# Two half-FFNs around an attention layer: the transposed input stays in PSUM, and b3 is added at other times

## What was changed

1. In phase 2 the transposes of a row's four chunks go to four PSUM banks and stay there; `experts_out` accumulates its six matmuls onto them. The two matmuls with the identity that put xt_hi and xt_lo into the job's bank are left out in phase 2. `hidden` has two banks there instead of four, and W two.
2. The order within a row of phase 2 is another: one chunk of t1 and one pair of `hidden` after each O.
3. GpSimd's additions of b3 in phase 2 wait for a point in each quarter of a row. In phase 0 they wait for the last tile's norm instead of the first's.

```diff
+        late_x_bank = banks[4:6] + banks[2:4]
+        def x_bank(f, c):
+            return late_x_bank[c] if is_late(f) else t_bank[c % 2]
+        def h_bank(f, c, k):
+            return in_bank[k] if is_late(f) else in_bank[(PAIR * c + k) % 4]
+        def late_bank(f, name):
+            return x_bank(f, int(name[1])) if name[0] == "O" else o_bank[int(name[1]) % 2]
...
             def t1(f, c, after_row, after_ffn):
-                if c >= 2:
+                if after_ffn:
+                    pe.wait_ge(s_obf, job_late(f - 1, f"O{c}") + 1)
+                elif is_late(f):
+                    pe.wait_ge(s_ina, IN_JOBS * B)
+                    pe.wait_ge(s_obf, late_base)
+                elif c >= 2:
                     pe.wait_ge(s_xtl, KC * f + c - 1)
...
             def hidden(f, c, after_row):
...
-                    if j >= 4:
+                    if is_late(f):
+                        pe.wait_ge(s_ina, IN_JOBS * B)
+                        pe.wait_ge(s_gelu, H_JOBS * f + j - 1)
+                    elif j >= 4:
...
             def experts_out(f, c, job, bank, first=False):
...
-                if not first:
-                    bank_free(job)
-                pe.matmul(bank[:], ident_r[:], use["xt_hi"][:, c, :], start=True, stop=False)
-                pe.matmul(bank[:], ident_r[:], use["xt_lo"][:, c, :], start=False, stop=False)
+                if not is_late(f):
+                    if not first:
+                        bank_free(job)
+                    pe.matmul(bank[:], ident_r[:], use["xt_hi"][:, c, :], start=True, stop=False)
+                    pe.matmul(bank[:], ident_r[:], use["xt_lo"][:, c, :], start=False, stop=False)
...
             for f in range(B, 2 * B):                    # TensorE
                 for c in range(KC):
                     if f > B:
-                        w3_tile(f - 1, c, job, bank_of(job))
-                    experts_out(f, c, job, bank_of(job))
+                        w3_tile(f - 1, c, job_late(f - 1, f"W{c}"), late_bank(f - 1, f"W{c}"))
+                    experts_out(f, c, job_late(f, f"O{c}"), late_bank(f, f"O{c}"))
+                    if c == 0 and f > B:
+                        t1(f, KC - 1, None, True)
+                    if c >= 1 and f + 1 < 2 * B:
+                        t1(f + 1, c - 1, None, True)
                     if c < 2:
-                        hidden(f, c + 2, B - 1, f > B)
-                    if f + 1 < 2 * B:
-                        if c in (1, 2):
-                            t1(f + 1, 2 * c - 2, None, True)
-                            t1(f + 1, 2 * c - 1, None, True)
-                        if c == 3:
-                            hidden(f + 1, 0, None, True)
-                            hidden(f + 1, 1, None, True)
+                        hidden(f, c + 2, None)
+                    elif f + 1 < 2 * B:
+                        hidden(f + 1, c - 2, None)
...
-            pool.wait_ge(s_rn, event(0, 0, True))        # GpSimd, phase 0
+            pool.wait_ge(s_rn, event(0, NT - 1, True))
             for t in range(NT):
                 residual_bias(0, t)
...
             for f in range(B, 2 * B):                    # GpSimd, phase 2
                 for c in range(KC):
+                    if f == B:
+                        pool.wait_ge(s_obf, job_late(f, f"O{c}") + 1)
+                    elif c in (1, 2) and f + 1 < 2 * B:
+                        pool.wait_ge(s_sel[c - 1], f + 2)
+                    else:
+                        pool.wait_ge(s_obf, job_late(f - 1, f"W{c}") + 1)
                     residual_bias(f, c)
...
             for f in range(B, 2 * B):                    # VectorE
                 for c in range(KC):
                     if f > B:
...
-                        w3_add(f - 1, c, job, bank_of(job))
-                    if f + 1 < 2 * B:
-                        if c == 0 and f > B:
-                            ve.wait_ge(s_t1, KC * (f + 1))
-                            normalise(f + 1, f + 1 - B)
-                        if c in (1, 2):
-                            select(f + 1 - B, f + 1, c - 1)
-                    z_split(f, c, bank_of(job_late(f, f"O{c}")))
-                    if f + 1 < 2 * B:
-                        if c in (1, 2):
-                            xt_split(f + 1, 2 * c - 2)
-                            xt_split(f + 1, 2 * c - 1)
-                        if c == 3:
-                            hidden_lo(f + 1, 0)
-                            hidden_lo(f + 1, 1)
+                        w3_add(f - 1, c, job_late(f - 1, f"W{c}"), late_bank(f - 1, f"W{c}"))
+                    if f + 1 < 2 * B and c in (1, 2):
+                        select(f + 1 - B, f + 1, c - 1)
+                    z_split(f, c, late_bank(f, f"O{c}"))
+                    if c == 0 and f > B:
+                        xt_split(f, KC - 1)
+                        if f + 1 < 2 * B:
+                            ve.wait_ge(s_t1, KC * (f + 1))
+                            normalise(f + 1, f + 1 - B)
+                    if c >= 1 and f + 1 < 2 * B:
+                        xt_split(f + 1, c - 1)
                     if c < 2:
                         hidden_lo(f, c + 2)
+                    elif f + 1 < 2 * B:
+                        hidden_lo(f + 1, c - 2)
```

More of the change, by code:

```diff
@@ L370, in event, with mm3 @@
                            and (whole or lo == 0))
[L373 to L376, removed]
+        def mm3(pe, res, a_hi, a_lo, b_hi, b_lo, start, stop, onto=False):
+            pe.matmul(res, a_hi, b_hi, start=start, stop=False, skip_group_check=onto)
+            pe.matmul(res, a_hi, b_lo, start=False, stop=False, skip_group_check=onto)
+            return pe.matmul(res, a_lo, b_hi, start=False, stop=stop, skip_group_check=onto)
         block = ctx.enter_context(nc.Block())
@@ L497, in t1 @@
                     pe.wait_ge(s_mse if c == 0 else s_qn, KC * (after_row + 1))
-                elif after_ffn:
-                    pe.wait_ge(s_xtl, KC * f - 1 + c)
                 for t in range(NT):
@@ L502, in t1, with hidden @@
                         xnw[:, t * D + c * P:t * D + (c + 1) * P])
-                    tp = pe.transpose(t_bank[c % 2][:, t * P:(t + 1) * P], src, ident[:])
+                    tp = pe.matmul(x_bank(f, c)[:, t * P:(t + 1) * P], src, ident[:], is_transpose=True,
+                                   start=(t == 0 or not is_late(f)), stop=(t == NT - 1 or not is_late(f)))
                 tp.then_inc(s_t1, 1)
-            def hidden(f, c, after_row, after_ffn):
+            def hidden(f, c, after_row):
                 use = ffn_set(f)
@@ L517, in hidden @@
                         pe.wait_ge(s_ina, IN_JOBS * after_row + 17 + j)
-                    elif after_ffn:
-                        pe.wait_ge(s_gelu, H_JOBS * f - 3 + j)
                 half = [slice(k * HALF, (k + 1) * HALF) for k in range(PAIR)]
-                dst = [in_bank[(PAIR * c + k) % 4][:] for k in range(PAIR)]
+                dst = [h_bank(f, c, k)[:] for k in range(PAIR)]
                 for k in range(PAIR):
@@ L546, in experts_out @@
                              use["w2_lo"][:].rearrange("p j c -> p (j c)")[:, out_cols], hi[:, k, :],
-                             lo[:, k, :], False, k == PAIR - 1)
+                             lo[:, k, :], False, k == PAIR - 1, is_late(f))
                 mm.then_inc(s_ob, 1)
@@ L565, in z_ready @@
                         pe.wait_ge(s_obf, job_ffn(f, f"O{k}") + 1)
-                bank_free(job)
+                if not is_late(f):
+                    bank_free(job)
+                elif f > B or t >= 2:
+                    pe.wait_ge(s_obf, job_late(*((f, f"W{t - 2}") if t >= 2 else (f - 1, f"W{t + 2}"))) + 1)
                 project(t, bank, use["z_hi"], use["z_lo"], w3_hi, w3_lo, chunk_wait=z_ready)
@@ L659, in row_end @@
                 t1(f, 2, b, False)
-                hidden(f, 0, b, False)
+                hidden(f, 0, b)
                 for name in ("A0", "A1"):
@@ L663, in row_end @@
                 t1(f, 3, b, False)
-                hidden(f, 1, b, False)
+                hidden(f, 1, b)
                 do("O0")
-                hidden(f, 2, b, False)
+                hidden(f, 2, b)
                 do("O1")
-                hidden(f, 3, b, False)
+                hidden(f, 3, b)
                 do("O2")
@@ L685, in _ @@
             logits(0)
-            hidden(0, 0, None, False)
-            hidden(0, 1, None, False)
+            hidden(0, 0, None)
+            hidden(0, 1, None)
             for c in range(KC):
@@ L691, in _ @@
                 if c < 2:
-                    hidden(0, c + 2, None, False)
+                    hidden(0, c + 2, None)
             pe.wait_ge(s_w3h, 1)
@@ L717, in _ @@
             route(1)
-            pe.wait_ge(s_obf, late_base)
             for c in range(KC):
-                t1(B, c, B - 1, False)
+                t1(B, c, None, False)
                 if c == 1:
                     logits(1)
-            hidden(B, 0, B - 1, False)
```

(76 more changed lines are left out.)

## What the kernel has to compute

```python
x = x + 0.5 * ffn(layernorm(x))
x = x + attn(layernorm(x))
x = x + 0.5 * ffn(layernorm(x))

def ffn(x):                      # 16 heads of 32 columns, 8 experts, top 2 of them per row
    gate, top = top_k(softmax(x.reshape(b, -1) @ switch_w.T + switch_b), 2)
    h = gelu(x_heads @ w1[top].T + b1[top])
    o = sum over the two experts of gate * (h @ w2[top].T + b2[top])
    return (x + o) @ w3.T + b3
```

## Baseline

| | us |
|---|---|
| median of 3 runs | 616.36 (616.2 to 616.84) |
| profiled execution, its own time | 614.85 |
| its span in the trace | 613.0 |
| TensorE busy | 544.9 (89%) |
| VectorE busy | 438.2 (71%) |
| ScalarE busy | 215.4 |
| GpSimd busy | 140.2 |

### One profiled run, no edit

One profiled execution on the slowest core, in us unless ns is written; L12 is line 12 of the kernel. 1 busy time (PEld: TensorE's weight loads), 2 busy tenths in 40 slices (PEclk: granted clock), 3 DMA queues, 4 the chain that ended last, 5 costly groups with the idle time before them and its releaser, 6 DMA issues.

```text
span 613.0 us, 8020 instructions
## 1 busy us (share of the span) xinstructions
PE 544.9 (89%) x2884; PEld 393.0 (64%) x2884; DVE 438.2 (71%) x796; ACT 215.4 (35%) x351; POOL 140.2 (23%) x131
## 2 busy tenths in 40 slices
PE   0584879999999999999999999999999647999997
PEld 0572556667676666668666667766668624676776
DVE  3678887986865776786386686656875879888742
ACT  0134543433614222441322262422220046646540
POOL 3140012354002324201324400132331413213000
PEclk9897989999999999999999999999999768899999
DMA  8994004000002000000200000020139530013012
GB/s 283 377 416 176 1 1 156 1 1 0 35 18 85 2 0 2 1 35 18 86 0 0 0 34 17 21 100 1 52 120 410 208 137 2 17 55 102 35 52 86
DMA packets 16607, 48.14 MB, mean 79 GB/s; under 512 B 1600, under 2 KB 1856, under 8 KB 15296
## 3 DMA queue, kind: packets, MB, share of 16 engines
q1 hardware_dynamic: 15760, 47.19, 20.6%
q10 hardware_dynamic: 816, 0.54, 0.4%
HBM read 39.33 MB, written 8.39 MB: 78 GB/s over the span
## 4 chain that ended last, share of the span: by engine, by line
PE 56%; DVE 19%; issue 13%; POOL 5%; DMA 3%; ACT 3%; SPq 0%; DVEq 0%; POOLq 0%; ACTq 0%
PE bank L374 8%; PE bank L633 7%; PE bank L376 7%; PE bank L626 7%; PE bank L375 7%; PE bank L627 7%; DMA x_chunk<-in_x 3%; POOL rs L995 3%; PE bank L503 2%; DVE h_lo L1184 2%; DVE xnw L1173 2%; PE bank L591 2%; DVE stats L1055 1%; PE bank L478 1%; DVE h_hi L1183 1%
## 5 line engine op out<-in xcount | busy, mean ns | idle before, releaser
L626 PE MATMUL bank<-xh,win_hi 128*128 128x512 f32 x304 | 136.6, 449 | 0.0
L627 PE MATMUL bank<-xl,win_hi 128*128 128x512 f32 x304 | 119.4, 393 | 0.0
L633 PE MATMUL bank<-xbf,win_lo 128*128 128x512 bf16 x320 | 83.0, 382 | 0.0
L995 POOL TENSOR_TENSOR rs<-ms,neg_half 128x16 f32<-128x16 f32 x16 | 49.2, 3076 | 127.7 <-ACT ms L839 127.7
L626 PEld LDWEIGHTS bank<-xh,win_hi 128*128 128x128 f32 x304 | 57.3, 189 | 17.3
L627 PEld LDWEIGHTS bank<-xl,win_hi 128*128 128x128 f32 x304 | 57.3, 188 | 10.4
L374 PE MATMUL bank<-w_hi,z_hi 128*128 128x512 f32 x128 | 51.9, 406 | 0.6 <-DVE z_lo L1202 0.5
L633 PEld LDWEIGHTS bank<-xbf,win_lo 128*128 128x128 bf16 x320 | 24.8, 98 | 40.9 <-issue 22.0
L376 PE MATMUL bank<-w_hi,z_lo 128*128 128x512 f32 x128 | 50.0, 391 | 0.0
L982 POOL TENSOR_TENSOR xa<-xa,b_half 128x512 f32<-128x512 f32 x28 | 41.2, 1498 | 38.0 <-DVE xnw L1173 38.0
L375 PE MATMUL bank<-w_lo,z_hi 128*128 128x512 f32 x128 | 49.9, 390 | 0.0
(11 more groups left out here) (179 smaller groups left out, 1095.0 us busy)
## 6 DMA issues: line engine op xcount, KB each, us to landing
route_w<-in_switch_w SPq DMA_DIRECT2D x4, 2048.0 KB, 14.2
route_w<-in_switch_w SPq DMA_DIRECT2D x16, 512.0 KB, 16.5
raw<-in_w_in SPq DMA_DIRECT2D x4, 1280.0 KB, 18.3
xa<-in_x SPq DMA_DIRECT2D x4, 1024.0 KB, 6.7
out<-x SPq DMA_DIRECT2D x16, 256.0 KB, 2.0
x_dram<-x1p SPq DMA_DIRECT2D x12, 256.0 KB, 2.0
xa<-x_dram SPq DMA_DIRECT2D x3, 1024.0 KB, 5.7
x_chunk<-in_x SPq DMA_DIRECT2D x2, 1024.0 KB, 23.3
```

The lines of the kernel that those rows point to most:

```text
L626: pe.matmul(bank[:], win_hi[:, c, r, k, :], xh[:, k, :], start=(k == 0), stop=False)
L627: pe.matmul(bank[:], win_hi[:, c, r, k, :], xl[:, k, :], start=False, stop=False)
L633: mm = pe.matmul(bank[:], win_lo[:, c, r, k, :], xbf[:, k, :], start=False, stop=(k == KC - 1))
L995: pool.tensor_tensor(rs[:], ms[:], neg_half[:], ALU.pow).then_inc(s_rs, 1)
```

## Forecast, written ahead of the run

TensorE was taken to bound the last phase, a chain through VectorE the two ends of the attention rows. 616.4 - 2 - 5.6 - 3 - 2 + 0.5 gave near 604 us, range 600 to 609.

## Timing with the edit

Change in run time: -2.4%.

The changed kernel took 601.6 us in the median of 4 runs (601.39 to 602.1), the kernel before 616.6 us beside it: a ratio of 0.9758, 95% interval 0.9745 to 0.977. Measured again beside the last experiment, it took 602.34 us against 615.55 us, 0.9783 (0.9762 to 0.9805). The profiled execution after took 602.1 us with a span of 600.1 us, 12.9 us under the span before. (Before's profiled execution was one of its quicker ones, 614.85 us; that is why the medians lie further apart than the spans.)

What follows compares the result with a forecast made beforehand.

Steps and rivals of the forecast that it cites:

- Phase 0, 2 us forecast: End of phase 0's norms: with b3 behind them, the subtraction and what follows (transposes, router, selection) start 2 us earlier.
- the subtraction reading PSUM would not suffer: Phase 0, subtraction after the fourth tile's normalisation: b3's additions on GpSimd were expected not to slow it.
- The 24 identity matmuls of the later rows, 5.6 us: Phase 2, last three rows: 24 left-out matmuls on TensorE's path, 0.24 us issue interval each, about 5.6 us saved.
- the 8 of the first row: Phase 2, first row: the 8 left-out identity matmuls lie in TensorE's waits for VectorE.
- First row, 3 us: Phase 2, first row: 3 us saved through free PSUM banks and faster normalisation of the second row.
- about 1.3 us from four free PSUM banks: Phase 2, first row: the banks remove the round trip between transposes and subtractions, about 1.3 us.
- 2 us from the faster normalisation: Phase 2, first row: normalising the second row's four tiles, 3.85 us beside GpSimd, should take about 2 us.
- up to 0.5 us: Phase 2, experts' first layer with two banks: GELU waits hidden by a 5 us step, except first pairs, up to 0.5 us.
- Waits of later rows, 2 us: Phase 2, later rows: TensorE's waits behind VectorE shrink, counted as 2 us saved of some 4 us.
- some 4 us by the busy times: Phase 2, later rows: the prediction's estimate of the waits there, some 4 us, of which 2 us were counted.
- TensorE is the limit in the later rows: Last phase: TensorE limits, busy all the time from 540 to 560 us, VectorE nearly so.

Runs made afterwards that it cites:

- the last experiment: Changed kernel with b3's additions of phases 0 and 2 both back at their old times; 614.31 us, ratio 0.9971 to the kernel before.

## Looking back

### Why the prediction was right in its sum and wrong in some of its parts

**The main cause: b3's additions on GpSimd no longer slow VectorE.** With b3's new times alone, put into the kernel before, the time fell from 617.22 to 606.79 us, 10.4 us (7.8 us by the spans of the two traces). Taking the new times out of the changed kernel cost 12.0 us, 614.31 against 602.34 us. All the rest alone (transposes kept in PSUM, identity matmuls left out, new order) gave 1.2 us, 614.31 against 615.55 us, with an interval of 0.6 to 3.0 us. Together, 13.2 to 15.0 us: b3 first, and the matmuls in full only with it.

**Sum: right.** Forecast was 604 us, the median was 601.6. Its terms (2 + 5.6 + 3 + 2 - 0.5) came to 12.1 us; the spans of the two traces differ by 12.9 us. That the terms add up so well is partly luck: in the first row too low a price for b3 and too low a price for the new waits behind two PSUM banks made up for each other.

**Phase 0, 2 us forecast: right in place and mechanism, slightly small.** The fourth tile's normalisation fell from 4.76 to 1.91 us, the subtraction behind it started 2.57 us earlier, and phase 2 began 2.26 us earlier. With b3 of phase 0 put back to its old time, the normalisation took 4.76 us again and phase 2 began 2.30 us later again. The start of phase 2 scatters by some 1.5 us between runs alike up to there, the subtraction's start by less than 0.2 us. That the subtraction reading PSUM would not suffer also held: 1.29 us with GpSimd active.

**The 24 identity matmuls of the later rows, 5.6 us: right, with a condition that was missed.** With 24 matmuls on zeros in their place the later rows took 5.48 us more, 0.228 us each; the record length of 0.40 us would have said 9.6 (24 times 0.40). That the 8 of the first row would give nothing held too: 32.97 us with zeros in their place, 32.93 us without. But while b3 was still added at its old times, the whole of the rest gave only 3.14 us in the later rows, since TensorE then still waited there for VectorE (idle 3.31 us, against none in the changed kernel).

**First row, 3 us: right size, wrong cause.** Forecast were about 1.3 us from four free PSUM banks, which take away the round trip in which the second pair of transposes waits until VectorE's subtractions have freed its bank, and 2 us from the faster normalisation, against at most 0.5 us for waits on the GELU. The first row fell from 36.44 to 33.29 us. With the banks and the order but b3 at its old times it took 36.20 us, next to nothing saved; with b3's new times and the old banks 32.47 us, less than with both (33.29 and 32.93 us in two runs). The free banks do what was forecast: the first matmul of the experts comes 9.07 us after the router's result instead of 10.94, and 10.64 with b3's new times alone. The step that failed is "up to 0.5 us", the price of having only two banks left for the experts' first layer: the second pair of its matmuls waits 2.77 us for the GELU of the first, more than five times that. The next row's transposes wait another 2.5 us for their banks, a wait that the forecast did not have. These two used up what the free banks had given; that is read from the waits, as no run gave the first layer more banks. b3, in turn, gave 3.97 us here, not 2; about 1.5 us of that stand in a stretch that TensorE went through at its lower clock in the kernel before and not with b3's new times, which the forecast did not look at, and of which it is not shown that b3 causes it.

**Waits of later rows, 2 us: right size, and the cause is b3.** Those waits (1.13 and 1.16 us for the split of a row's first chunk) stood behind a normalisation of 3.86 us and, after it, h_lo at 2.79 us. b3's new times alone took 2.26 us from the later rows of the kernel before. The forecast put the waits at "some 4 us by the busy times" and counted half of them; TensorE was idle only 2.30 us there.

**That TensorE is the limit in the later rows holds only with b3's new times.** The forecast called VectorE nearly as busy from 540 to 560 us; its busy time was 9.47 us in the first half and 6.50 us in the second. But what counts is where it is slow: when b3's additions in phase 2 went back to their old times in the changed kernel, VectorE lost 4.1 us in one chunk of the second row, the later rows took 4.32 us more and the whole kernel 609.35 us instead of 601.6.

**The order and the banks gave no time of their own by these runs.** With TensorE's work equal (zeros in place of the identity) and b3 at its new times, the later rows took 80.92 us in the new order and 80.66 us in the old.

Left open: about 2 us between the difference of the medians in the first measurement (15.0 us) and that of the spans (12.9 us). Runs of the kernel before ranged from 615.03 to 617.76 us, with granted clocks of 0.958 to 0.969; where in the span they differ is not in the traces, which exist for one run of it.

### What to carry to other kernels

When two engines share access to a memory, the price of the one that looks idle stands in the other's durations: compare the mean length of the same instruction beside it and alone (here 0.54 against about 1 us for one tile) before looking at waits. Move such work next to instructions that do not collide, here those that read PSUM. Work taken from one engine is worth its issue interval only where no other engine is close behind; price both in the same chunk. Banks freed for one wait are taken from another: list every wait that the new allocation creates and price it at the start of the pipeline, where nothing hides it (here 2.77 us for a wait put at 0.5).

### What the runs showed of the hardware

How much VectorE loses beside GpSimd depends on where its operands lie. A subtraction of two SBUF tiles takes about 0.65 us, two of them 1.29 us alone, 1.87 to 2.23 us when one addition of b3 falls beside them, and 2.78 to 3.46 us beside several. The z_lo instruction, with one input from PSUM, takes 0.74 to 0.75 us either way. The Trainium skill states this in "SBUF — State Buffer", section "Who interferes with whom": a VectorE instruction with two SBUF inputs contends with a GpSimd instruction that reads SBUF, one with at most one such input (outside the faster modes) does not, and a tensor_scalar can enter those modes. The traces agree, in both kinds: the normalisation, a tensor_scalar with one SBUF tile, takes 3.85 us beside GpSimd and 1.91 us without.

GpSimd loses too: an addition of b3 takes 1.55 us on average (1547 ns) in phase 2 of the kernel before, and 1.29 us (1287 ns) where it is spread.

Accumulating matmuls onto banks that TensorE had filled by float32 transposes costs no time that shows: a chunk's six matmuls start 0.23 us apart, as before.

The same matmuls start 0.43 us apart while TensorE is granted its lower clock (0.50 of full, 1.2 GHz; the kernel before at 522 to 524 us) and 0.23 us apart at the full one. In phase 2 the lower clock was granted in the first row, 13.7 to 23.9 us of it, and in the later rows in no run.
